# Convolution powers in small pieces over three stages, 32-row score matmuls, and new orders

## What was changed

- The complex product `times` is written out in instructions of at most 256 elements a partition, and as a generator that yields after each.
- The powers are made in three stages on GpSimd: starts and squarings in the tiled stage, the first three doublings in the differential stage, the last in the narrow one. For that, the exponential and sine that they need (`waves`) and a reciprocal (`magnitudes`) move from the end of the tiled stage to a beat within it. The copies of the powers by VectorE are replaced by DMA.
- The products are no longer made at the start of the narrow stage but by a beat behind its heads' first passes, in bank 0 of either stream in turn.
- The keys are no longer padded with zeros. Score matmuls of both stages contract the 32 rows of their head or map. Four memsets' worth of zeros and 16 DMAs go.
- In the differential stage the keys are copied in one instruction instead of four, and maxima and exponentials are handed over for each map.
- In the narrow stage the split of the maxima moves from VectorE to GpSimd (three steps instead of five), and one scaling from GpSimd to ScalarE.
- All the beats of the three stages are new.

```diff
     def times(self, e, rows, out, a, b, m):
-        e.tensor_tensor(t[:, 0], a, by(0), ALU.mult)
-        self.link(e, e.tensor_tensor(t[:, 1], a, by(1), ALU.mult))
-        e.tensor_tensor(out[:, 0], t[:, 0, 0], t[:, 1, 1], ALU.subtract)
-        self.link(e, e.tensor_tensor(out[:, 1], t[:, 1, 0], t[:, 0, 1], ALU.add))
+        for n in range(m):
+            for x in range(2):
+                step = e.tensor_tensor(t[:, x, :, n:n + 1], a[:, :, n:n + 1], by(x), ALU.mult)
+                yield
+        self.link(e, step)
+        for n in range(0, m, 2):
+            two = slice(n, min(n + 2, m))
+            e.tensor_tensor(out[:, 0, two], t[:, 0, 0, two], t[:, 1, 1, two], ALU.subtract)
+            yield
+            step = e.tensor_tensor(out[:, 1, two], t[:, 1, 0, two], t[:, 0, 1, two], ALU.add)
+            yield
+        self.link(e, step)
...
@@ tiled stage @@
             g.kernel.arguments(e)
+            for _ in g.kernel.first_powers(e):
+                pass
...
-            by_beat(x for s in streams for x in s.on_scalar(e))
-            g.kernel.waves_on_scalar(e)
+            by_beat([waves(e)] + [x for s in streams for x in s.on_scalar(e)])
...
@@ differential stage @@
-            for ck in range(NC):
-                for s in streams:
-                    e.memset(s.k[:, ck, :, :], 0.0).then_inc(padded.sem, 1)
-            g.kernel.starts(e)
-            g.kernel.finish(e)
+            for k in (0, 1, 2):
+                for _ in g.kernel.double(e, k):
+                    pass
...
-                    e.matmul(self.B[p][:, 0:128], self.q[:, ck, 0:128], self.k[:, ck, r, 0:128], start=False, stop=False)
-                    mm = e.matmul(self.B[p][:, 128:W], self.q[:, ck, 128:T], self.k[:, ck, r, :], start=False, stop=True)
+                for queries, keys, columns in ((slice(0, 128), slice(0, 128), slice(0, 128)), (slice(128, T), slice(0, T), slice(128, W))):
+                    for p in range(2):
+                        first = 32 * (2 * (h % 2) + p)
+                        r = slice(first, first + 32)
+                        m = e.matmul(self.B[p][:, columns], self.q[r, ck, queries], self.k[r, ck, keys], start=False, stop=queries.start > 0)
...
@@ narrow stage @@
-                return (self.q16[r, 0, :], self.k16[r, 0, :]) if ck == 0 else (self.q16[:, ck, :], self.k_heads[:, ck - 1, h % 4, :])
+                return self.q16[r, ck, :], self.k16[r, ck, :]
...
-            for s in streams:
-                g.kernel.past_powers(e, s.z)
-                e.memset(s.k_heads[:, :, :, :], 0.0).then_inc(s.zeroed.sem, 1)
-            by_beat(s.last_pieces(e, 1, x) for s in streams for x in range(2))
+            by_beat([kernel_powers(e)] + [s.last_pieces(e, 1, x) for s in streams for x in range(2)]
+                    + [s.max_pieces(e, ck) for s in streams for ck in chunks])
...
-        kernel_banks = [s.B[n] for s in streams for n in (2, 3)]
+        kernel_banks = [s.B[0] for _ in range(2) for s in streams]
...
-            g.kernel.keep_powers(e)
```

More of the change, by code:

```diff
@@ L1399, in _ @@
             e.wait_ge(*weights.all)
-            by_beat(x for s in streams for x in s.on_vector(e))
-            g.kernel.magnitudes_on_vector(e)
+            by_beat([magnitudes(e)] + [x for s in streams for x in s.on_vector(e)])
             for s in streams:
@@ L1734 @@
 NARROW_BEATS = {
[L1735 to L1738, removed]
+    "third": -32.69, "powers": 2.55, "power_step": -1.37, "kernel": 126.98, "kernel_step": -71.35, "kernel_copy": 6.54, "lag": -0.48,
+    "norm1": -54.51, "norm2": -21.31, "affine": -20.53, "values": 28.75, "v": 27.22, "heads": 26.94, "head": 2.87, "max": -2.44,
+    "split": -14.95, "rows": 1.91, "add": -0.82, "second": 2.81, "exp": 6.34, "av": 0.78, "o_back": 8.67, "o_turn": 2.26, "o": -0.55,
+    "end": 4.46, "ot": 17.14, "wo": 5.06, "h1": 1.1, "up": 6.76, "gelu": 48.65, "down": 40.36, "x1": 42.55, "halves": -1.59, "half": 7.92,
+    "keys": 5.32, "project": 7.14, "first": -2.99, "rest": 1.45, "pieces": 7.16, "late": 6.32,
 }
@@ L1780, in __init__ @@
                 self.q16, self.k16 = sb("q16", [128, NC, T], BF16), sb("k16", [128, NC, T], BF16)
[L1783 to L1787, removed]
+                self.scaled = sb("scaled", [128, 2, NC // 2, T], BF16)
                 self.v = sb("v", [128, CH, H3, ROWS])
@@ L1806, in __init__ @@
                 self.score, self.max = done("score", H3), done("max", H3)
-                self.split, self.rows, self.added = done("split", 5 * NC), done("rows", NC), done("added", NC)
+                self.split, self.rows, self.added = done("split", 3 * NC), done("rows", NC), done("added", NC)
                 self.less, self.exp, self.av = done("less", H3), done("exp", H3), done("av", NC)
@@ L1897, in max_rows @@
                 yield self.head(4 * ck + 3) + b["rows"]
-                e.wait_ge(*self.split.of(0, 5 * ck + 4))
+                e.wait_ge(*self.split.of(0, 3 * ck + 2))
                 for t in range(CH):
@@ L1972, in pieces_on_scalar @@
                 e.activation(part, self.rest_of(hf, x), ACT.Copy).then_inc(self.second.sem, 1)
+                if hf:
+                    yield self.half(hf, x, "third")
+                    e.wait_ge(*self.second.of(0, 2 + x))
+                    e.activation(self.scaled[:, x, :, :], part, ACT.Copy, scale=later[:, 2 * x + 1:2 * x + 2]).then_inc(self.third.sem, 1)
             def exps(self, e, h):
@@ L2033, in last_pieces @@
                 if hf:
[L2035 to L2038, removed]
                     e.wait_ge(*self.third.of(0, x))
-                    e.tensor_tensor(part, scaled, self.rest_of(hf, x), ALU.add).then_inc(self.pieces[hf].sem, 1)
+                    for n in range(0, NC // 2, 2):
+                        two = slice(n, n + 2)
+                        m = e.tensor_tensor(part[:, two, :], self.scaled[:, x, two, :], self.rest_of(hf, x)[:, two, :], ALU.add)
+                    m.then_inc(self.pieces[hf].sem, 1)
                 else:
@@ L2089, in on_vector, with kernel_powers @@
                 return ([self.inputs(e)] + [self.rest(e, hf, x) for hf in range(2) for x in range(2)] + [self.last_pieces(e, 0, x) for x in range(2)] + [self.maxima(e, h) for h in hs]
-                        + [self.max_pieces(e, ck) for ck in chunks] + [self.normalise(e, ck) for ck in chunks] + [self.residuals(e)])
+                        + [self.add_rows(e, ck) for ck in chunks] + [self.normalise(e, ck) for ck in chunks] + [self.residuals(e)])
         streams = [Stream(z) for z in range(SEQ)]
-        kernel_banks = [s.B[n] for s in streams for n in (2, 3)]
+        kernel_banks = [s.B[0] for _ in range(2) for s in streams]
+        def kernel_powers(e):
+            yield b["powers"]
+            for n, _ in enumerate(g.kernel.last_powers(e)):
+                yield b["powers"] + b["power_step"] * (n + 1)
         def kernel_products(e):
             yield b["kernel"]
-            for n in g.kernel.products(e, kernel_banks):
+            for n in g.kernel.products(e, kernel_banks, [s.added.of(0, NC - 1) for s in streams]):
                 yield b["kernel"] + b["kernel_step"] * (n + 1)
@@ L2109, in _ @@
         def _(e):
+            g.load_next(e)
+            g.kernel.move_powers(e)
             g.kernel.order(e)
-            g.load_next(e)
-            for hf in range(2):
-                for s in streams:
-                    s.keys_alone(e, hf)
         @block.gpsimd
@@ L2261, in starts @@
         self.link(e, e.tensor_copy(tr[P, 1, :], w[P, 0, 1, :]))
-        self.times(e, P, PQ[P, :, 1:2, :], one(par[P, 2:4, :]), tr[P, 0:2, :], 1)
+        yield from self.times(e, P, PQ[P, :, 1:2, :], one(par[P, 2:4, :]), tr[P, 0:2, :], 1)
         self.link(e, e.tensor_tensor(tr[P, 3, :], par[P, 1, :], self.magnitude[:, :], ALU.mult))
@@ L2265, in starts @@
         self.link(e, e.tensor_scalar(tr[P, 1, :], tr[P, 3, :], -1.0, None, ALU.mult))
-        self.times(e, P, PQ[P, :, 0:1, :], PQ[P, :, 1:2, :], tr[P, 0:2, :], 1)
+        yield from self.times(e, P, PQ[P, :, 0:1, :], PQ[P, :, 1:2, :], tr[P, 0:2, :], 1)
         e.memset(PQ[Q, 0, 0, :], 1.0)
@@ L2271, in double, with squarings @@
         m = 1 << k
-        self.times(e, slice(0, 2 * NS), self.PQ[:, :, m:2 * m, :], self.PQ[:, :, 0:m, :], self.w[:, k, :, :], m)
-    def finish(self, e):
+        yield from self.times(e, slice(0, 2 * NS), self.PQ[:, :, m:2 * m, :], self.PQ[:, :, 0:m, :], self.w[:, k, :, :], m)
+    def squarings(self, e):
         w, Q = self.w, slice(NS, 2 * NS)
@@ L2278, in finish, with first_powers, last_powers, products @@
         for _ in range(4):
-            self.times(e, Q, one(w[Q, 0, :, :]), one(w[Q, 0, :, :]), w[Q, 0, :, :], 1)
+            yield from self.times(e, Q, one(w[Q, 0, :, :]), one(w[Q, 0, :, :]), w[Q, 0, :, :], 1)
         for k in range(3):
-            self.times(e, slice(0, 2 * NS), one(w[:, k + 1, :, :]), one(w[:, k, :, :]), w[:, k, :, :], 1)
-        for k in range(4):
-            self.double(e, k)
```

(30 more changed lines are left out.)

96 lines of the change are left out of this document (39 added, 57 removed).

## The computation

```python
def _L2_attn_ref(X, ...):                       # differential attention, 8 heads, DH = 16
    A1 = jnp.einsum('bhqd,bhkd->bhqk', Q1, K1) * scaling
    A2 = jnp.einsum('bhqd,bhkd->bhqk', Q2, K2) * scaling      # both masked causally
    attn = jax.nn.softmax(A1, axis=-1) - lam * jax.nn.softmax(A2, axis=-1)
    O = jnp.einsum('bhqk,bhkd->bhqd', attn, V)
    ...
def _L2_ffn_ref(x, ...):                        # 32 narrow heads of 4
    att = jnp.einsum('bqhd,bkhd->bhqk', q, k) / np.float32(np.sqrt(hd))
    p = jax.nn.softmax(att, axis=-1)
    o = jnp.einsum('bhqk,bkhd->bqhd', p, v).reshape(B, S, D) @ wo + x
    ...                                         # one expert per group of tokens, gelu
def _s4d_kernel(log_A_real, A_imag, C_re, C_im, log_dt, length):
    A = -jnp.exp(log_A_real) + 1j * A_imag
    dtA = jnp.exp(log_dt)[:, None] * A
    Ct = C * (jnp.exp(dtA) - 1.0) / A
    V = jnp.exp(dtA[:, :, None] * l[None, None, :])           # powers of exp(dtA)
    return 2.0 * jnp.real(jnp.einsum('hn,hnl->hl', Ct, V))
```

## The kernel as it stood

| | |
|---|---|
| time, median of 3 runs | 854.35 us (853.9 to 854.97) |
| the profiled execution's own time | 853.69 us |
| its span on the slowest core | 851.9 us |
| busy in the span | PE 724.4, DVE 630.3, ACT 519.0, POOL 403.0 us |
| differential stage on that core | from about 583 to 675 us |
| narrow stage | from about 675 to 812 us |
| PE busy in 620 to 640 us; clock granted to TensorE | 8.99 of 20 us; 0.78 |
| DVE busy, POOL busy in the same 20 us | 19.72, 19.61 us |
| clock in 715 to 740 us, and in 745 to 780 us | 0.50, and 1.00 |
| clock in 640 to 660 us, and in 660 to 680 us | 0.71, 0.66 |

### Its profile

How to read it: one execution, slowest core, us unless ns; L and a number is a source line. 1 busy time by engine, 2 the same in 40 slices (tenths; PEclk the granted TensorE clock), 3 DMA queues, 4 the chain that set the end, 5 groups by cost and what they waited for, 6 DMA issues and landing times. The chain is left out here.

```text
span 851.9 us, 19736 instructions; the slowest of 8 cores (845.1 to 851.9 us)
## 1 busy us (share of the span) xinstructions
PE 724.4 (85%) x7765; PEld 505.3 (59%) x7765; DVE 630.3 (74%) x1264; ACT 519.0 (61%) x1174; POOL 403.0 (47%) x431
## 2 busy tenths in 40 slices
PE   6878999899899989898988997698958777688873
PEld 4754676577557656665775576466747564244561
DVE  3559977996888799689959982355998539799455
ACT  3326876777677777767767864456835446266632
POOL 1507755673666467456736750506992255400000
PEclk9799999999999999999999998898987687599997
DMA  8311101050106013210501010303002010100000
GB/s 236 116 33 45 41 8 28 18 158 20 45 2 176 1 45 88 91 44 2 175 3 44 8 41 1 99 2 81 2 0 50 1 52 20 31 1 2 1 1 12
DMA packets 18604, 38.85 MB, mean 46 GB/s; under 512 B 6216, under 2 KB 12360, under 8 KB 16464
## 3 DMA queue, kind: packets, MB, share of 16 engines
q1 hardware_dynamic: 18512, 37.59, 15.7%
HBM read 24.21 MB, written 0.26 MB: 29 GB/s over the span
## 5 line engine op out<-in xcount | busy, mean ns | idle before, releaser
L1015 POOL TENSOR_TENSOR wb_work<-wb_work,wb_tab 128x256 f32<-128x256 f32 x192 | 158.6, 850 | 53.6 <-DVE wb_work L941 53.1
L762 PE MATMUL bank<-wb_w_qkv,wb_ysh 128*128 128x512 f32 x192 | 103.3, 621 | 5.2 <-DVE wb_ysh L1085 3.6
L1020 POOL TENSOR_TENSOR wb_work<-wb_work 128x512 f32<-128x512 f32 x48 | 63.3, 1320 | 73.3 <-DVE wb_work L949 72.4
L861 ACT ACTIVATE wb_work<-bank 128x512 f32<-128x512 f32 x96 | 56.9, 593 | 55.3 <-PE bank L762 54.7
L949 DVE TENSOR_TENSOR wb_work<-wb_work,wb_tab 128x512 f32<-128x512 f32 x96 | 81.5, 849 | 0.2
L1026 POOL TENSOR_TENSOR wb_pr<-wb_pr,wb_den 128x512 f32<-128x512 f32 x48 | 50.0, 1042 | 52.3 <-DVE wb_den L971 52.3
L768 PEld LDWEIGHTS bank<-ident,wb_work 128*128 128x128 f32 x384 | 44.6, 140 | 50.4 <-DVE wb_work L954 26.5
L935 DVE TENSOR_REDUCE wb_ss<-wb_work 128x8 f32<-128x512 f32 x96 | 65.2, 679 | 12.2 <-ACT wb_work L861 12.2
L941 DVE SCALAR_TENSOR_TENSOR wb_work<-wb_rn,bank 128x512 f32<-128x512 f32 x96 | 65.1, 678 | 10.4 <-ACT wb_rn L867 8.4
L768 PE MATMUL bank<-ident,wb_work 128*128 128x128 f32 x384 | 59.8, 278 | 9.2 <-DVE wb_work L954 9.2
L898 ACT ACTIVATE wb_pt<-bank 64x512 f32<-64x512 f32 x96 | 56.3, 587 | 6.3 <-PE bank L804 5.8
(11 more groups left out here) (477 smaller groups left out, 1799.5 us busy)
## 6 DMA issues: line engine op xcount, KB each, us to landing
wb_w_qkv<-in_L_ffn_Wqkv SPq DMA_DIRECT2D x6, 1536.0 KB, 8.5
wb_vs<-wb_v SPq DMA_DIRECT2D x12, 768.0 KB, 5.2
wb_w_o<-in_wb_wo SPq DMA_DIRECT2D x6, 512.0 KB, 9.4
wb_w<-in_L_ffn_W SPq DMA_DIRECT2D x6, 341.0 KB, 9.6
wb_vs<-wb_v SPq DMA_DIRECT2D x12, 128.0 KB, 5.8
wb_w<-in_wb_w SPq DMA_DIRECT2D x6, 192.0 KB, 9.7
sk_operands<-sk_PQ SPq DMA_DIRECT2D x2, 512.0 KB, 5.4
wb_scales<-in_wb_scales SPq DMA_DIRECT2D x6, 128.0 KB, 6.7
```

The source lines that it names most:

```text
L762: e.matmul(self.B[n % 2][:, :], self.ysh[:, 128 * t:128 * t + 128], w.w_qkv[:, l % 2, f:f + 512], start=True, stop=True).then_inc(self.qk. ...
L861: e.activation(self.sq[:, n % 2, :], self.B[n % 2][:, :], ACT.Square).then_inc(self.squared.sem, 1)
L1015: a = e.tensor_tensor(rb[:, :, o:o + 32], hat[:, :, s:s + 32], tab[:, l % 2, 2 * j + 1, t:t + 1, o:o + 32].to_broadcast([128, 8, 32]), ALU ...
L1020: e.tensor_tensor(ra, ra, rb, ALU.add).then_inc(self.rotated[0].sem, 1)
```

## Timing with the edit

New time over old: 0.9713, so faster.

| | before | after |
|---|---|---|
| time, median of 4 runs each | 854.55 us (853.9 to 854.97) | 829.62 us (828.67 to 832.0) |
| ratio, 95% interval | | 0.9713 (0.9691 to 0.9735) |
| span of the slowest core in the profiled execution | 851.9 us (core 5) | 826.9 us (core 4) |
| tiled stage | 46.3 us | 53.4 us |
| differential stage | 92.3 us | 66.7 us |

What follows compares the result with a forecast made beforehand. The prediction had VectorE and ScalarE pace the differential stage until large GpSimd doublings held VectorE up. Its terms, 22 + 12 + 7 + 3 - 8 = 36 us, gave 818, set at 820 us with something kept back; range 804 to 843, 8 times in 10.

Steps and rivals of the forecast that it cites:

- Differential stage: Differential stage: ending VectorE holds, bringing heads forward and a higher clock behind them were to save 22 us.
- main step: Differential stage: large GpSimd products hold up VectorE's difference instructions; small pieces end that, about 16 us lost between 618 and 645 us.
- three terms: Differential stage: about 16 us from ended holds, 3 from heads coming forward, 3 from a higher clock behind them.
- The higher clock behind the heads: Differential stage, behind its heads: a higher clock was to be worth another 3 us.
- Narrow front: Start of the narrow stage: products delaying the second norm and a memset holding one instruction leave the path, 12 us saved.
- First two chunks: Narrow stage, first two chunks: no wait for zeros, key DMAs and large GpSimd work, 7 us saved.
- Six other chunks: Narrow stage, six other chunks: 3 us saved since the split leaves VectorE.
- strongest rival: Narrow stage: 32-row matmuls leave the clock at 0.5, six chunks cost 25 us more, kernel 857 us; chance of slower 0.07.
- Products behind the heads: Narrow stage, behind the heads: the products placed there were to cost 5 us.
- Tiled stage: Tiled stage: GpSimd work beside VectorE and an earlier table switch were to cost 3 us.

## Afterwards

### Why the prediction was right on the whole, and wrong on the chunks

The prediction said 820 us, 804 to 843, by a sum of 36 us. Measured were 829.6 us, 24.9 us less than before. The main cause of the gain is that GpSimd's convolution powers no longer run beside the heads of the differential stage: with the powers left out there and nothing else changed, the old kernel's stage took 74.0 us instead of 92.3, and the kernel 836.2 us where it had taken 855.0; the new kernel's stage takes 66.7. The main cause of what is missing from the forecast is that score matmuls of 32 rows let TensorE's clock fall in the narrow stage: with that stage's scores over 128 rows again, and all else of the change in place, the kernel took 811.3 us.

- **Differential stage, forecast -22, measured -25.6 us (92.3 to 66.7).** Right in the main step, and one of its three terms missed. The step was that large GpSimd products hold VectorE's difference instructions up (7.09 us for a pair that took 1.03 beside small work). The prediction set that pair beside a GpSimd instruction of 4.57 us, which had just ended; it stood beside the next two, of 4.49 and 2.34 us, so the hold itself was read rightly. Small pieces alone, in the old place, took the kernel from 854.0 to 844.3 us, with pairs at 1.64 us where the new kernel, with GpSimd silent by then, has 0.75. The whole work out of the stage gives 18.3 us. So about half of the 18.3 is the size of the pieces, and the rest that GpSimd is gone from beside the heads. With large instructions in the new place this stage stayed at 66.5 to 67.7 us, since they end before the first difference. The Trainium skill says in "SBUF — State Buffer", section "Who interferes with whom", that VectorE and GpSimd share a port pair that one of them holds for a whole instruction. The trace agrees: the two differences of the 7.09 us, from 635.34 to 642.43 us, run as long as the GpSimd instructions of 4.49 and 2.34 us beside them, from 635.25 to 642.15 us. By PE's rows, the first scores came 3.0 us sooner in the stage (10.8 us for 13.8), as forecast, though there the clock was 1.00 where it had been 0.75, and no run says how much of it is the key copy and the missing zeros. The stretch of the heads became 25.3 us shorter (38.3 for 63.6), where 16 us were forecast. Beside the missing holds, a head whose scores contract 32 rows takes 2.25 us on a PE without gaps instead of 2.58, 5.3 us for 16 heads by an estimate, and the prediction had no term for that. The higher clock behind the heads, forecast to give 3 us, did not come: it was 0.54 where it had been 0.67, and that part grew by 2.7 us (17.7 for 15.0).
- **Narrow front, forecast -12, measured -16.5 us (40.3 to 23.8).** The mechanism held, and the size was too small. VectorE's wait before the second norm fell from 8.11 to 2.18 us and the held scaling from 4.71 to 0.41 us, 10.2 us together. With the products and zeros gone, the projections behind the norms also come sooner, at a clock of 1.00 for 0.84. With large product instructions put back into the new kernel, a scaling took 4.07 us again and the narrow stage about 5 us more.
- **First two chunks, forecast -7, measured -5.8 us (28.5 to 22.7).** Nearly right. Their clock is 0.55, as it had been 0.50.
- **Six other chunks, forecast -3, measured +10.1 us (50.8 to 60.9).** This is the step that failed. The prediction took the split of the maxima off VectorE as the whole effect and kept the old clock of 1.00, though it named the fall of the clock as its strongest rival. The clock became 0.67. The rival was right in kind and too strong in size: it had the clock at its lower level throughout and 25 us more. In truth each chunk starts at the upper level, falls during its scores, where PE waits 0.35 us at a time at most, and pays the 32 value matmuls at the lower level, 3.64 us instead of the 1.93 that they take behind scores of 128 rows. A chunk takes 10.16 us instead of 7.59, six of them 15.4 us more. PE's idle time isn't the reason: the old kernel had 1.00 in these chunks with PE busy for 44.39 of 50.9 us, the new one 0.67 with 56.85 of 60.9 us. The old trace could have warned. Its first chunk already had 32-row scores, PE worked through them without a gap from 731.3 to 739.9 us at a clock of 0.50, and the clock came back to 1.00 only behind them. The prediction used the second chunk, which shares this stretch with the first, as the rival's price and gave the rival no term in its sum. The step with VectorE's work was right, and bigger than forecast: with 128-row scores the new order gives 7.59 us where the old had 8.47, or 6 x 0.88 = 5.3 us. The term missed was the price of 32 rows. Whether it is the few rows or the overlap of matmuls on different rows that lets the clock fall stays open.
- **Products behind the heads, forecast +5, measured +5.7 us (18.1 to 23.8).** Right; 32 matmuls of the products stand there for 7.30 us.
- **Tiled stage, forecast +3, measured +7.1 us (46.3 to 53.4).** Too small. The stage got five more table loads of 1.28 us and 23.4 us more of GpSimd's work, and its clock went from 0.90 to 0.78. On the slowest core PE waits 2.24 us for a norm with two such loads, and its pairs of expert matmuls behind it take 1.06 us at the lower clock instead of 0.59, for some 8 us. One table load ahead, which spares four, takes that wait away and left the kernel at 831.8 us; the old order of the stage on top of it left 831.5 to 833.3. So neither the loads nor the new order is the whole of it. With the load ahead, one core took 46.8 us and another 53.7: 1.7 us of the difference stand in the last block of 20 matmuls (4.58 or 6.27 us by the clock), the rest in the clock with which the stage began and behind a wait of 2.01 us for VectorE. Part of the 7.1 us is not the change's either: in the kernel with 128-row scores, whose tiled stage is the same, six cores took 50.5 to 51.7 us. That GpSimd beside VectorE starts the loss is argued from waits of 2.01 and 2.87 us for VectorE, and not shown.

By the measured terms, -25.6 - 16.5 - 5.8 + 10.1 + 5.7 + 7.1 = -25.0 us, the difference of the two spans. The forecast's terms on the gaining side were 44 us, 3 of them for the six chunks; the other 41 measured 47.9. Its losing terms were 8 us, and the losses measured 22.9, the six chunks among them. That the total fell within the stated range is partly luck: the six chunks and the tiled stage were 17 us worse than forecast, and the differential stage and the narrow front 8 us better. Gains that were read as waits in rows of the old trace came out well. The largest loss comes from a state that the old trace showed for one chunk, 32-row scores at the lower clock, and that the sum left at nothing.

### What to carry to other kernels

Before heads of a small dimension are put into 32-row parts of TensorE, look at the clock granted to the matmuls that stand behind them: the zeros and copies that are saved may be paid back at the lower clock. Here scores over 128 rows made a chunk of the narrow stage faster by 2.57 us, while in the differential stage, where more work over 128 rows stands between the scores, 32 rows made a head faster by 0.33 us at a clock of 1.00. Look also whether the old trace already holds a piece of the new state. Put GpSimd's work where VectorE is not on the path; where both must work, cut it small, which gave here about half of what taking it away gives. Where a change merges something that pays (order, placement) with something that costs (row parts), the sum can look like a success and still hide the cost, so run the parts singly.

### What the runs showed of the hardware

- The clock fell during nearly gapless scores (PE busy for 4.54 of 5.10 us) when they were matmuls of 32 rows, and not in the same order with 128 rows (4.76 of 4.90 us): 0.82 and 0.50 against 1.00 in the two parts of a chunk.
- With 32-row scores and PE without a gap for 8.6 us, the clock stayed at 0.50 in the old kernel's first narrow chunk. In the new kernel's differential stage, with 32-row scores among other matmuls over 128 rows, it was 1.00 for 33.7 us.
- VectorE's differences of two tiles in SBUF took 7.09 us a pair beside GpSimd instructions of 4.49 and 2.34 us, 1.64 us beside pieces of 0.75 us, and 0.75 us alone.
- Row parts do work at the same time. The trace of the new kernel's PE has

```profile
715.48 0.27 PE L1870 MATMUL bank<-nh_k,nh_q 32*128 32x256 bf16 x1
715.49 0.27 PE L1890 MATMUL bank<-nh_q,nh_k 32*128 32x256 bf16 x1
```

  two matmuls within 0.28 us, where two of them one after the other take 0.38 us. The Trainium skill says in "TensorEngine Tiling (Array Packing)", section "Overview", that the parts work as independent arrays and may give a higher throughput. The trace agrees as to the overlap; the measured chunk of the narrow stage was slower all the same, since the lower clock stands against it.
- One program can take different times in one stage on the cores of one chip: with the table load ahead, the tiled stage took 46.8 us on some cores and 53.8 on others, with equal shapes.
- A table load took 1.28 us on ScalarE each time, and the next function started 0.01 us behind it.
